# A histogram's one-hots by sixteen scalar compares per group instead of two broadcast compares

## The edit

The two broadcast compares of a group become sixteen compares, two for each tile, each against one column per partition. That column is a float32 scalar operand, so `lot_columns` first converts the eight low and eight high parts of a group from bf16 into one of two small buffers. It does so for the next group ahead of the last two tiles of the present one, and a new semaphore, `lot_cols`, tells that they are there. The ranking keeps the broadcast compares.

```diff
+        lot16 = [take(2 * GROUP) for _ in range(2)]
...
+            def lot_columns(grp, b):
+                v.tensor_copy(lot16[b][:, 0:GROUP], lo_bf[:, bass.ds(grp * GROUP, GROUP)])
+                v.tensor_copy(lot16[b][:, GROUP:2 * GROUP], hi_bf[:, bass.ds(grp * GROUP, GROUP)]).then_inc(lot_cols, 1)
+
             def hist_round(i):
                 for b in range(2):
                     grp = 2 * i + b
+                    dve.wait_ge(lot_cols, grp + 1)
                     at_least(dve, hist_mm, grp - 1)
-                    one_hot_lo(b, grp * GROUP)
-                    one_hot_hi(b, grp * GROUP).then_inc(hist_oh, 1)
+                    for s in range(GROUP):
+                        if s == GROUP - 2 and not (isinstance(grp, int) and grp == IN_GROUPS - 1):
+                            at_least(dve, hist_oh, grp)
+                            lot_columns(grp + 1, 1 - b)
+                        v.tensor_scalar(oh_lo[b][:, s * P:(s + 1) * P], iota_bf[:], lot16[b][:, s:s + 1], None,
+                                        ALU.is_equal)
+                        ins = v.tensor_scalar(oh_hi[b][:, s * HEAD_TILES:(s + 1) * HEAD_TILES], iota_bf[:, 0:HEAD_TILES],
+                                              lot16[b][:, GROUP + s:GROUP + s + 1], None, ALU.is_equal)
+                    ins.then_inc(hist_oh, 1)
+            lot_columns(0, 0)
             rounds(dve, IN_ROUNDS, hist_round)
```

More of the change, by code:

```diff
@@ L269, in build @@
         hist_mm = sem("hist_mm")
+        lot_cols = sem("lot_cols")
         to_pe = sem("to_pe")
```

## What the kernel has to compute

```python
h = relu(layernorm(x));  x = x + _L0(h, edge_weight, beta, eps, edge_index)
h = relu(layernorm(x));  x = x + _L1(h, relation_emb, fc_w, fc_b, edge_index, edge_type)
# inside both layers, with head = src and tail = dst:
ex    = exp(score - segment_max(score, head)[head])
denom = segment_sum(ex, head)
out   = segment_sum((ex / denom[head])[:, None] * emb[tail], head)
```

## The kernel as it stood

| | |
|---|---|
| time, median of 3 runs | 19388.02 us (19379.93 to 19393.37) |
| profiled execution, its span | 19368.7 us |
| VectorE (DVE) busy | 9954.5 us, 51% |
| GpSimd (POOL) busy | 13057.3 us, 67% |
| TensorE matmuls (PE) busy | 11680.4 us, 60% |
| from 400 to 1000 us of the span | DVE busy 600.00 us, PE matmuls 247.91 us, POOL 0 |
| granted TensorE clock in that stretch | 1.00 |

### One profiled run, no edit

The page is one execution under the profiler, slowest core; times in us unless marked ns, Lnnn a source line. Parts: engine busy times, 40 slices in busy tenths (PEclk is TensorE's granted clock), DMA queues, the critical chain, the costliest instruction groups (busy, mean ns, idle before and its releaser), DMA issues.

```text
span 19368.7 us, 258341 instructions
## 1 busy us (share of the span) xinstructions
PE 11680.4 (60%) x63013; PEld 11009.6 (57%) x63014; DVE 9954.5 (51%) x29402; ACT 3376.3 (17%) x12184; POOL 13057.3 (67%) x13237
## 2 busy tenths in 40 slices
PE   1456777666613333333326777778774777777775
PEld 0346666555513333333326777777774777777775
DVE  4986666666652222222234555555553555555554
ACT  0011111111111111111111111121111211111111
POOL 0047777777727777777746777777773777777774
PEclk9986555666655555555555555555555555555555
DMA  0000000000011111111133333333343333333334
GB/s 28 0 1 2 2 2 2 2 2 2 2 42 25 25 25 25 25 25 25 25 44 90 103 103 101 103 102 102 103 100 67 102 102 103 103 103 102 103 103 83
DMA packets 1513278, 1068.07 MB, mean 55 GB/s; under 512 B 1205931, under 2 KB 1243563, under 8 KB 1511467
## 3 DMA queue, kind: packets, MB, share of 16 engines
q0 software_dynamic: 422912, 552.71, 13.2%
q1 hardware_dynamic: 1089580, 505.15, 9.9%
HBM read 799.49 MB, written 257.43 MB: 55 GB/s over the span
## 4 chain that ended last, share of the span: by engine, by line
POOL 51%; issue 30%; DVE 8%; DMA 5%; PE 3%; another core or an unknown queue 1%; DVEq 1%; POOLq 1%; ACT 0%; SPq 0%
POOL arena L543 33%; POOL arena L525 16%; DMA sorted_records<-arena 4%; DVE arena L722 3%; POOL sorted_records L509 2%; PE bank L1395 1%; PE bank L1350 1%; DVE arena L784 1%; PE bank L1429 0%; DMA arena<-hop_table,idx_c 0%; DVE arena L816 0%; PE bank L1321 0%; DVE arena L813 0%; DVE arena L807 0%
## 5 line engine op out<-in xcount | busy, mean ns | idle before, releaser
L543 POOL DMA_INDIRECT arena<-hop_table,idx_c x6656 | 6588.7, 990 | 2578.2 <-issue 2027.5
L509 POOL DMA_INDIRECT sorted_records<-arena x3232 | 3160.9, 978 | 2157.9 <-DVE arena L816 1296.2
L1395 PEld LDWEIGHTS bank<-arena 128*128 128x128 f32 x19968 | 4535.7, 332 | 0.1
L1395 PE MATMUL bank<-arena 128*128 128x65 f32 (+1 forms) x19968 | 4514.1, 406 | 0.0
L525 POOL DMA_INDIRECT arena<-xn_table,idx x3328 | 3303.5, 993 | 1353.3 <-issue 1013.9
L1456 PE MATMUL bank<-arena 128*128 x13312 | 2998.3, 416 | 302.1 <-DVE arena L1126 302.1
L1456 PEld LDWEIGHTS bank<-arena 128*128 128x128 f32 x13312 | 2933.3, 333 | 336.5 <-issue 336.5
L1391 PE MATMUL bank<-zeros_wide,zeros_bf 128*128 128x264 bf16 x2496 | 1032.3, 414 | 3320.4 <-issue 2762.2
L645 ACT ACTIVATE arena<-arena 128x64 f32<-128x64 f32 x6656 | 1679.4, 335 | 5899.9 <-DVE arena L1137 5851.2
L1391 PEld LDWEIGHTS bank<-zeros_wide,zeros_bf 128*128 128x128 bf16 x2496 | 462.3, 185 | 3460.4 <-issue 2874.7
L1003 DVE TENSOR_TENSOR arena<-arena,bank 128x264 f32 x832 | 357.4, 430 | 3336.7 <-PE bank L1395 3336.7
(11 more groups left out here) (260 smaller groups left out, 10795.4 us busy)
## 6 DMA issues: line engine op xcount, KB each, us to landing
gathered_rows<-arena SPq DMA_DIRECT2D x832, 256.0 KB
arena<-gathered_rows SPq DMA_DIRECT2D x832, 256.0 KB
arena<-hop_table,idx_c POOLq DMA_INDIRECT x6656
arena<-xn_table,idx POOLq DMA_INDIRECT x3328, 2.4
sorted_records<-arena POOLq DMA_INDIRECT x3232, 2.1
hop_table<-arena SPq DMA_DIRECT2D x28, 448.0 KB, 3.0
sorted_records<-arena SPq DMA_DIRECT2D x1, 6656.0 KB, 17.1
arena<-sorted_records SPq DMA_DIRECT2D x1, 6656.0 KB, 18.4
```

Of the source, the lines that this page charges most:

```text
L509: g.indirect_dma_start(out=sorted_d, out_offset=bass.IndirectOffsetOnAxis(ap=dest8[k][:, s:s + 1], axis=0), in_=rec8[k][:, 4 * s:4 * s + 4 ...
L543: indirect.indirect_dma_start(out=rows[k][:, s * ROW:(s + 1) * ROW], out_offset=None, in_=hop_d, in_offset=bass.IndirectOffsetOnAxis(ap=id ...
L1395: ins = t.matmul(in_window(window, tiles[s], first, n, width), one_hot[:, s * P:(s + 1) * P], right[:, s * W0:s * W0 + width], start=False ...
```

## Measured

Change in run time: +1.4%.

| | before | after |
|---|---|---|
| time, median | 19389.01 us (19379.93 to 19393.37) | 19660.65 us (19658.18 to 19664.89) |
| profiled execution, its span | 19368.7 us | 19656.9 us |
| histogram stage, first compare (or the first copy, for the new form) to the reading of the counts | 333.56 to 1151.08: 817.5 us | 333.37 to 1418.68: 1085.3 us |

The kernel became slower by 1.4% (ratio 1.014, 95% interval 1.0126 to 1.0155), some 272 us. The stage alone grew by 267.8 us, so practically all of it lies where the change was made. (VectorE's part of the stage starts at 333.56 us, not at about 318 us, and ends at 1151.08 us; its length is as forecast.

A forecast was written before the change was run, and what follows sets the result against it. VectorE alone was taken to bound the histogram stage; starts, copies and elements of 1.15 + 0.16 + 0.47 = 1.78 us per group save 0.24 us, 97 us over 404 groups, giving 19290 us, between 19200 and 19420.

The forecast's parts named there:

- its length is as forecast: Histogram stage before the change: 404 groups of 2.02 us on VectorE, so about 816 us.
- the element rate: New histogram compares: one tensor source, all 16-bit, 0.26 ns per element if 16-bit halves 0.52; 0.47 us per group.
- the sum: One histogram group after the change: 1.15 + 0.16 + 0.47 = 1.78 us, 0.24 us less than before.
- the start of a compare: New histogram compares: about 72 ns fixed each, from 8-element instructions of 0.08 us; sixteen starts are 1.15 us per group.
- the stage and its bound: Histogram stage: VectorE alone sets the pace, 2.02 us per group; everything behind waits, so gains go straight into the end.
- the copies made ahead: Histogram stage: copies for the next group come two tiles ahead, so their semaphore should not be waited for.
- TensorE's 0.83 us per group: Histogram stage: TensorE's eight matmuls, put at 0.84 us per group, still fit behind VectorE.
- The way that was named as the strongest to the other side: Histogram compares: rate stays 0.52 ns, 2.25 us per group, 93 us more, 19481 us; slower overall got 0.2.
- a longer start for the per-partition scalar: Sixteen new histogram compares per group: 10 ns more on each would cost 65 us; no chance of its own.
- the rival that was sized: Histogram compares: the element rate staying at 0.52 ns, 93 us more, 19481 us; no chance of its own.

## Afterwards

### Why the prediction was wrong

The forecast was 19290 us, faster by 97 us; the kernel took 19660.65 us, slower by 272 us. The stage, its bound and the element rate were read rightly; one term of the sum, the start of a compare, was put at 72 ns and measured about 130.

**Right: the stage and its bound.** It was said that VectorE alone sets the pace in the histogram stage, that TensorE fits in behind it, and that a gain or loss there goes straight into the end. The stage grew by 267.8 us and the time by 272 us; VectorE stayed busy without a gap from 400 to 1000 us, so the copies made ahead were not waited for there, and TensorE's 0.83 us per group still fitted.

**Right: the element rate.** The sum took 0.26 ns per 16-bit element of a compare with one tensor source, half of what a row of 32-bit elements showed, though no row of the kernel before had it. Compares of 512 and of 32 elements, added to the kernel before, took 260.8 and 139.4 ns, which is 0.253 ns per element. The Trainium skill (VectorE: DVE Perf Modes, "The perf-mode tier table") lists such an operation on bf16 in SBUF at 4x, and the runs agree: 0.253 ns is a quarter of the 1.03 ns that an element took in the compares with two tensor inputs. The row behind the 32-bit rate was of int32; fp32 compares with a constant, added to the kernel before, took 135.4 ns for 128 elements, which less a start of 69 ns is 0.52 ns per element too. The way that was named as the strongest to the other side, a rate that stays at 0.52 ns, did not happen.

**Wrong: the start of a compare.** The step that failed is "about 72 ns are fixed". It was taken from instructions of eight elements that have no per-partition scalar, and laid on sixteen that each have one. So the sum had 1.15 us for the sixteen starts of a group; measured, they took about 2.08 us (the group's 2.68 us less 0.14 us for the copies and 0.46 us for the elements at 0.253 ns). A short instruction without such an operand does take that: the copies of the columns take 72 ns, and a compare with a constant takes 101.3 ns for 128 elements, 69 ns of it without the elements. The Trainium skill (Vector Engine (DVE) Microarchitecture Reference, "5.2 Measured stream behaviour on trn2") gives about 75 ns per instruction; these rows are near it, and the compares with a column, at 128 to 132 ns without their elements, are not.

**The main cause: a scalar column costs about 60 ns in every compare that has one.** The changed kernel's compares took 160.8 ns (128 wide) and 156.7 ns (98 wide); with constants in place of the columns, and nothing else different in that stage, they took 101.3 and 95.3 ns, and a group 1.71 us instead of 2.68 us. That is below the 2.02 us of the broadcast compares: without this cost the sixteen short compares would have won. A second scalar column, added to the compares of every other group, cost another 60 to 61 ns each, and 195.5 us in the kernel's time. On 32-bit elements the column cost 60.5 ns as well. These two added columns are written once, ahead of the stage, so a wait for a freshly written column is not the cause. Sixteen columns in 404 groups are 16 x 404 x 60 ns = 388 us; against the gain of some 123 us that constants would have brought, that leaves 265 us of loss, and 272 us were measured.

The prediction did name "a longer start for the per-partition scalar" and priced it at 65 us for every 10 ns, but gave it neither a size nor a chance of its own. At 60 ns that very price is 388 us. The range reached only to 19420 us, which holds no more than 20 ns of it, and it left out even the rival that was sized, at 19481 us. The rows to ask were in the kernel's ranking stage, where the compare of line 784 has a column and the custom reduction of line 792 has none; between the rows stand reads of their accumulators:

```profile
1401.90 0.35 DVE L784 SCALAR_TENSOR_TENSOR arena<-bank,arena,earlier 128x128 f32<-128x128 f32 x1
...
1402.17 0.48 DVE L784 SCALAR_TENSOR_TENSOR arena<-bank,arena,earlier 128x256 f32<-128x256 f32 x1
...
1402.58 0.26 DVE L792 CUSTOM_DVE_ANT_0 arena<-bank,arena 128x98 f32<-128x98 f32 x1
...
1402.76 0.26 DVE L792 CUSTOM_DVE_ANT_0 arena<-bank,arena 128x98 f32<-128x98 f32 x1
```

From start to start the former takes 270 ns for 128 elements and 406 ns for 256, the latter 180 ns for 98; with 1.06 ns per element taken off (the difference of the two widths), some 134 and 76 ns are left. They differ in more than the column, so they would have been a hint and no proof, but a hint of 58 ns against a forecast gain of 15 ns per compare (0.24 us over sixteen) was worth a wider range.

**What stays open.** Where in an instruction the 60 ns arise is not shown, only that they come once per column and in instructions that have one. All columns here were 32-bit in SBUF. Reading the bf16 columns directly was not tried; by an estimate from the copies' 144 ns per group it would spare 58 us, so most of the loss would stay if such a column costs the same.

### What to carry to other kernels

Price a short instruction by one with the same kinds of operands: on this VectorE a per-partition scalar column cost about 60 ns on top of a start of about 70 ns, with 16-bit and with 32-bit elements, and a constant cost nothing that shows. Splitting one broadcast compare of eight tiles into eight compares with columns trades its slow elements for eight starts; with 128 ns of start and 0.25 ns per element against 1.03 ns per element, the elements saved must outweigh the starts, and for tiles of 98 to 128 elements they do not. An estimate from these figures, with the copies counted, puts the balance at some 165 elements per tile; no run tried it. When a sum rests on a term that every one of thousands of instructions pays, put its uncertainty into the range at that multiple.

### What had not been expected of the hardware

The costs of two scalar columns in one instruction add up: 161.4 ns with one, 222.3 ns with two, 101.3 ns with none, at 128 elements. A second arithmetic operation with a constant added nothing that shows (161.4 ns against 160.8 ns).
